# A decoder block's cross attention: the value mix in quarters of TensorE's array, and a subtraction moved to GpSimd

## The edit

The channels of the cross attention are put in order of heads on the host, so that head h has the channels 8h to 8h+7. The four heads of a chunk then have 32 channels next to each other, and the values of all heads fit in one 128x128 matrix: it is transposed once, and each chunk gives 32 output partitions of its own, instead of four products that are added up. The low part of the router's tokens is subtracted on GpSimd instead of VectorE.

```diff
-R_HM, R_WQ, R_WK, R_WV, R_WM, R_B = 0, XH, P + XH, 2 * P + XH, 3 * P + XH, 4 * P + XH
+XG = XH // XJ
+R_HM, R_GM = 0, XH
+R_WQ = R_GM + XG
...
+BY_HEAD = np.arange(P).reshape(XD, XH).T.reshape(P)
+def head_masks():
+
+    head = np.arange(P)[:, None] // XD
+    return np.concatenate([head == np.arange(XH)[None, :], head % XG == np.arange(XG)[None, :]], 1).astype(np.float32)
...
-    vbd = at("vbd", [P, XH, XK], WOH + 4 * KB)
+    vbd = at("vbd", [P, XG, XK], WOH + 4 * KB)
-    vbT = at("vbT", [P, 2, XJ, P], WOH + 8 * KB)
+    vbT = at("vbT", [P, 2, P], WOH + 8 * KB)
...
         def vtranspose(b):
             pe.wait_ge(vbd_ok, b + 1)
             pe.wait_ge(qx_ok, min(b + 2, B))
-            for j in range(XJ):
-                mm = pe.transpose(b_query[:, j * P:(j + 1) * P],
-                                  vbd[:, :, :].rearrange("p h k -> p (h k)")[:, j * P:(j + 1) * P], ident)
-            mm.then_inc(vbT_ps, 1)
+            pe.transpose(b_query[:, 0:P], vbd[:, :, :].rearrange("p h k -> p (h k)"), ident).then_inc(vbT_ps, 1)
...
             for j in range(XJ):
-                mm = pe.matmul(b_mix[:, :], vbT[:, b % 2, j, :], pxT[:, b % 2, j, :], start=(j == 0), stop=(j == XJ - 1))
+                own = slice(j * P // XJ, (j + 1) * P // XJ)
+                mm = pe.matmul(b_mix[own, :], vbT[:, b % 2, own], pxT[:, b % 2, j, :], start=True, stop=True)
             mm.then_inc(xv_ps, 1)
...
-            act.activation(vbT[:, b % 2, :, :], b_query[:, :].rearrange("p (j c) -> p j c", j=XJ),
-                           ACT.Copy).then_inc(vbT_ok, 1)
+            act.activation(vbT[:, b % 2, :], b_query[:, 0:P], ACT.Copy).then_inc(vbT_ok, 1)
...
-        def lo_h3T(b):
-            dve.wait_ge(h3T_ok, b + 1)
-            if b:
-                dve.wait_ge(z_ps, b)
-            dve.tensor_tensor(h3T_lo[:, :, :], h3T[:, :, :], h3T_hi[:, :, :].bitcast(F32),
-                              ALU.subtract).then_inc(h3T_lo_ok, 1)
-
...
-            if routes:
-                lo_h3T(fa)
...
-            pool.tensor_tensor(vbd[:, :, :], kvx[:, 1, b, :].unsqueeze(1).broadcast_to([P, XH, XK]),
-                               spread(hmask, XK), ALU.mult).then_inc(vbd_ok, 1)
+            pool.tensor_tensor(vbd[:, :, :], kvx[:, 1, b, :].unsqueeze(1).broadcast_to([P, XG, XK]),
+                               spread(gmask, XK), ALU.mult).then_inc(vbd_ok, 1)
...
+        def lo_h3T(b):
+            pool.wait_ge(h3T_ok, b + 1)
+            if b:
+                pool.wait_ge(z_ps, b)
+            pool.tensor_tensor(h3T_lo[:, :, :], h3T[:, :, :], h3T_hi[:, :, :].bitcast(F32),
+                               ALU.subtract).then_inc(h3T_lo_ok, 1)
+
...
-        for s in range(B):
+        for s in range(B + 2):
             for i in range(NT):
                 t = NT * s + i
-                if i == 0:
+                if i == 0 and s < B:
                     own_values(s)
-                pool.wait_ge(xrz_ok, t + 1)
-                pool.tensor_tensor(ex[:, t % 3, :, :], ex[:, t % 3, :, :], spread(xrz[:, t % 2, :], XK),
-                                   ALU.mult).then_inc(xn_ok, 1)
+                if s < B:
+                    pool.wait_ge(xrz_ok, t + 1)
+                    pool.tensor_tensor(ex[:, t % 3, :, :], ex[:, t % 3, :, :], spread(xrz[:, t % 2, :], XK),
+                                       ALU.mult).then_inc(xn_ok, 1)
                 if i == 0 and s + 1 < B:
                     own_keys(s + 1)
+                if i == 1 and s >= 2:
+                    lo_h3T(s - 2)
```

More of the change, by code:

```diff
@@ L77, in constants @@
     return c
-R_HM, R_WQ, R_WK, R_WV, R_WM, R_B = 0, XH, P + XH, 2 * P + XH, 3 * P + XH, 4 * P + XH
+XG = XH // XJ
+R_HM, R_GM = 0, XH
+R_WQ = R_GM + XG
+R_WK, R_WV, R_WM, R_B = R_WQ + P, R_WQ + 2 * P, R_WQ + 3 * P, R_WQ + 4 * P
 R_ALL = R_B + 4
-def head_mask():
-    return (np.arange(P)[:, None] % XH == np.arange(XH)[None, :]).astype(np.float32)
+BY_HEAD = np.arange(P).reshape(XD, XH).T.reshape(P)
+def head_masks():
+    head = np.arange(P)[:, None] // XD
+    return np.concatenate([head == np.arange(XH)[None, :], head % XG == np.arange(XG)[None, :]], 1).astype(np.float32)
 def weight_units():
@@ L262, in program @@
     hmask = cs[:, R_HM:R_HM + XH]
+    gmask = cs[:, R_GM:R_GM + XG]
     bank = [ctx.enter_context(nc.psum_tensor(f"bank{i}", [P, HID], F32)) for i in range(8)]
@@ L1711 @@
     column = lambda n: g[X + n].reshape(P, 1)
+    by_head = lambda n: g[X + n].reshape(P, -1)[BY_HEAD]
     ins = {
@@ L1714 @@
         "consts": constants(),
-        "small": _np.concatenate([head_mask(), g[X + "Wq"].T, g[X + "Wk"].T, g[X + "Wv"].T,
-                                  g[X + "Wm"].T, column("bq"), column("bk"), column("bv"), column("bm")], axis=1),
+        "small": _np.concatenate([head_masks(), by_head("Wq").T, by_head("Wk").T, by_head("Wv").T, g[X + "Wm"].T[BY_HEAD],
+                                  by_head("bq"), by_head("bk"), by_head("bv"), column("bm")], axis=1),
         "ctxT": g["ctx_4096"].transpose(0, 2, 1),
```

## The computation

```python
x = x + attn(layernorm(x))                      # 32 heads, the bulk of the work
x = x + xattn(layernorm(x), ctx, ctx, ...)      # the part that is changed
x = x + ffn(layernorm(x))                       # top-16 of 64 experts of rank 8

def xattn(query, key, value, ...):              # B, D, N, H, K = 8, 128, 512, 16, 32; HD = D // H = 8
    q = Wq @ query + bq;  k = Wk @ key + bk;  v = Wv @ value + bv
    k = einsum('bdn,nk->bdk', k, proj_k);  v = einsum('bdn,nk->bdk', v, proj_v)
    q, k, v = (t.reshape(b, HD, H, -1) for t in (q, k, v))   # channel c belongs to head c % 16
    prob = softmax(einsum('bdhn,bdhk->bhnk', q, k) / HD ** 0.5)
    x = einsum('bhnk,bdhk->bdhn', prob, v)
    return Wm @ x.reshape(b, HD * H, -1) + bm
```

## Where the time went without the edit

| | |
|---|---|
| time, median of three runs | 909.01 us (903.87 to 909.13) |
| the profiled execution, time and span | 907.87 us, 906.1 us |
| TensorE matmul (PE) | busy 857.1 us, 95% |
| VectorE (DVE) | busy 679.3 us, 75% |
| ScalarE (ACT) | busy 503.5 us, 56% |
| GpSimd (POOL) | busy 539.8 us, 60% |
| chain that ended last | PE 85%, DVE 9%, issue 3%, ACT 2%, POOL 1% |

### Profiler output for the unedited kernel

The page is one execution under the profiler, slowest core; times in us unless marked ns, Lnnn a source line. Parts: engine busy times, 40 slices in busy tenths (PEclk is TensorE's granted clock), DMA queues, the critical chain, the costliest instruction groups (busy, mean ns, idle before and its releaser), DMA issues.

```text
span 906.1 us, 15399 instructions
## 1 busy us (share of the span) xinstructions
PE 857.1 (95%) x4980; PEld 702.0 (77%) x4980; DVE 679.3 (75%) x1336; ACT 503.5 (56%) x1324; POOL 539.8 (60%) x536
## 2 busy tenths in 40 slices
PE   4799999999999999999999999999999967999996
PEld 3688888888888888888888888888888734666664
DVE  7636877678777868686878677777778768889964
ACT  2645666666565657565665666565665425444431
POOL 0446766767676768585866767676776526433210
PEclk9899999999999999999999999999999999999999
DMA  7401011001100110101011101100010000000000
GB/s 248 147 24 47 13 48 47 25 24 36 37 24 24 38 46 13 48 25 36 12 48 37 34 25 35 36 24 25 24 36 13 0 1 1 13 13 12 13 24 24
DMA packets 26783, 31.68 MB, mean 35 GB/s; under 512 B 2624, under 2 KB 15168, under 8 KB 26704
## 3 DMA queue, kind: packets, MB, share of 16 engines
q1 hardware_dynamic: 26704, 30.69, 11.3%
HBM read 28.59 MB, written 2.10 MB: 34 GB/s over the span
## 4 chain that ended last, share of the span: by engine, by line
PE 85%; DVE 9%; issue 3%; ACT 2%; POOL 1%; DMA 0%; SPq 0%; DVEq 0%; ACTq 0%; POOLq 0%
PE bank L540 6%; PE bank L538 6%; PE bank L539 6%; PE bank L605 6%; PE bank L606 6%; PE bank L595 6%; PE bank L580 6%; PE bank L568 6%; PE bank L499 4%; PE bank L501 3%; PE bank L500 3%; PE bank L549 3%; PE bank L557 3%; PE bank L589 3%; PE bank L751 2%
## 5 line engine op out<-in xcount | busy, mean ns | idle before, releaser
L1588 POOL TENSOR_TENSOR qr<-qs,cst 128x512 f32<-128x512 f32 x64 | 83.1, 1298 | 152.9 <-ACT qs L941 152.9
L538 PE MATMUL bank<-wq_hi,hT_hi 128*128 128x512 f32 x256 | 110.5, 432 | 0.0
L949 ACT ACTIVATE eq<-qs,qmx 128x128 f32<-128x128 f32 x256 | 99.7, 398 | 13.7 <-DVE qmx L1256 13.7
L941 ACT ACTIVATE qs<-bank 128x512 f32<-128x512 f32 x64 | 38.3, 598 | 123.0 <-PE bank L540 123.0
L605 PE MATMUL bank<-wo_hi,oF 128*128 128x512 f32 x256 | 104.8, 409 | 1.3 <-ACT oF L974 1.3
L1256 DVE TENSOR_REDUCE qmx<-qs 128x4 f32<-128x512 f32 x64 | 43.8, 685 | 77.5 <-ACT qs L941 77.5
L540 PE MATMUL bank<-wq_hi,hT_lo 128*128 128x512 f32 x256 | 101.7, 397 | 0.0
L606 PE MATMUL bank<-wo_lo,oF 128*128 128x512 f32 x256 | 101.4, 396 | 0.0
L539 PE MATMUL bank<-wq_lo,hT_hi 128*128 128x512 f32 x256 | 100.7, 394 | 0.0
L499 PE MATMUL bank<-wkv_hi,hT_hi 128*128 128x256 f32 x256 | 87.4, 342 | 8.2 <-ACT v L890 3.5
L1581 POOL TENSOR_TENSOR qswap<-qs,cst 128x256 f32<-128x256 f32 x128 | 91.6, 737 | 0.0
(11 more groups left out here) (187 smaller groups left out, 2398.6 us busy)
## 6 DMA issues: line engine op xcount, KB each, us to landing
raw<-in_Wq SPq DMA_DIRECT2D x32, 256.0 KB, 2.8
raw<-in_Wo SPq DMA_DIRECT2D x32, 256.0 KB, 2.7
xs<-in_x SPq DMA_DIRECT2D x8, 256.0 KB, 4.3
raw<-in_Wk SPq DMA_DIRECT2D x16, 128.0 KB, 2.3
raw<-in_Wv SPq DMA_DIRECT2D x16, 128.0 KB, 2.6
ctx_sb<-in_ctxT SPq DMA_DIRECT2D x4, 512.0 KB, 7.1
out_x<-fin SPq DMA_DIRECT2D x8, 256.0 KB, 2.0
raw<-in_AT SPq DMA_DIRECT2D x4, 256.0 KB, 2.7
```

Source lines behind the costliest of these rows:

```text
L538: pe.matmul(Qp[:, :], hi[c], wq_hi[k % 2][:, c, :], start=(c == 0), stop=False)
L949: op = act.activation(eq[:, g, :], qs[:, g, :], ACT.Exp, bias=qmx[:, g:g + 1], accum_out=qsm[:, g:g + 1])
```

## Measured

Faster: a run takes 0.64% less time than it did.

The changed kernel takes 903.68 us (median of 12 runs, 899.26 to 904.83), the kernel before 908.98 us (median of 12, 903.87 to 910.9). The ratio is 0.9936 with a 95% interval of 0.9923 to 0.995: about 5.8 us, or 0.64%, faster. That is inside the range of the prediction and on the side it forecast, but short of its sum of 9.5 us.

A forecast was written before the change was run, and what follows sets the result against it. The prediction took VectorE as the limit, with TensorE nearly full: 7 us from six rounds, about 1.5 from the first drained round and about 1 from the second, 9.5 us of 909.01, giving 900 us, range 892 to 908.

The forecast's parts named there:

- its sum of 9.5 us: Whole kernel: 7 us from six rounds, about 1.5 us in the first drained round, about 1 us in the second round.
- VectorE and TensorE are both nearly full, and relieving one of them alone would buy little.: Loop round of 17.56 us: waits almost wholly on VectorE, hardly a gap on TensorE, so relieving one alone buys little.
- About 1.0 us of the mix remains if the quarters run side by side.: Value mix on TensorE: four products fall from 3.44 us to about 1.0, 2.4 us less per round.
- The rival in which they run one after the other: Value mix quarters run serially: 917 us with costly shape switches, about 907 without extra cost; no separate chance given.
- the three transposes: Value transposes on TensorE: three of four go, saving 0.3 us by 12 matrix products busy for 1.8 us.
- VectorE stays the limit, at about 16.3 us a round, 1.2 us in each of six rounds.: Rounds that attend and route: VectorE loses 1.38 us per round but still sets the round; 7 us in all.
- ready just where the down product starts at present: Low part on GpSimd, some 1.1 us after the second normalised block: ready near 848.5, down product now starts at 848.66.
- About 1.5 us in the first drained round, about 1 us in the second round.: Gains outside the six rounds: 1.5 us where the mix stands alone on TensorE's way, 1 us in the second round.

## Review

### Why the prediction was right in its mechanism, and where 9.5 us became 5.8

The change takes 5.8 us off 909 (0.64%), because it relieves both engines that bound a round of the cross attention, and gives part of the gain back in two places: in five of the six rounds that attend and route, GpSimd delivers the low part 1.3 to 1.4 us too late, and in the drain, the last three rounds, TensorE runs some of its products at half its clock.

- *VectorE and TensorE are both nearly full, and relieving one of them alone would buy little.* Right, and shown. With the mix in quarters alone the steady rounds kept their 18.1 us, because VectorE needs that long: 16.67 us of work, 0.7 us of wait for ScalarE and short gaps between its instructions (907.03 us, ratio 0.9979). With the subtraction moved alone rounds 4 and 5 also kept 18.1 us, because TensorE was busy all the time, 18.10 of 18.10 us (910.19 us, ratio 1.0026). Only both together moved them.
- *About 1.0 us of the mix remains if the quarters run side by side.* Right: 1.06 us. With the same four products in one quarter of the array it was 3.62 us, so it is the separate quarters that do it. The step from the mix to the next product fell from 3.44 to 1.11 us, 2.3 us less for the 2.4 forecast. The rival in which they run one after the other did not come about. (For the three transposes the prediction's own row gives 0.45 us, 1.8 us by 12, and not 0.3; its sum does not use them.)
- *VectorE stays the limit, at about 16.3 us a round, 1.2 us in each of six rounds.* This is the step that failed; 7 us were forecast. The round that it started from, 17.56 us, was one of the last, which lack a normalisation of 0.46 us; rounds 3 to 5 take 18.1 us. They fell to 17.5, not by 1.2 but by 0.4 to 0.6 us each, because the subtraction came behind two other GpSimd instructions, took 1.27 us instead of 1.1, and the down product waited 1.30 us for it. The prediction had seen that it would be ready just where the down product starts at present, and still took VectorE for the limit, although a shorter mix brings TensorE there earlier. With the subtraction directly behind the first normalised block the wait went and the rounds took 16.77 us, 1.3 under before: VectorE's limit, as a further run showed that took 0.46 us off VectorE and brought them to 16.23. Round 2, where one stage is not yet at work, gained 2.35 us, more than its 1.2. The six rounds together gained 5.6 us of the 7 (the sum of the differences from round 2 to round 7).
- *About 1.5 us in the first drained round, about 1 us in the second round.* Both sizes were right: 14.01 to 12.54 us in the profile in which the clock held there (13.87 in the one in which it fell), and 1.0 us from the first block to the first residual (24.21 to 23.22 us).
- *What the sum left out: the drain behind it.* It had no term for the last two rounds, which have no mix. They grew from 20.2 to 22.3 us in one profile and to 23.9 in another, and in the first the drained round ahead of them lost its gain as well. GpSimd's slower subtraction (1.27 us against 0.69 on VectorE) costs 0.5 us in each of the two drained rounds that route: with the clock held, putting it back on VectorE there took the first drained round from 12.54 to 12.04 us and the rest from 20.68 to 20.20. The greater part is the clock. In the change TensorE was busy in 1.43 of the 3.5 us ahead of a product, and during that product the granted clock was 0.67 of full speed, a mix of the levels of 1.2 and 2.4 GHz; the kernel before was busy in 2.51 of 4.4 us there and kept 1.00. Transposes in TensorE's waits, whose results nobody reads, kept the clock at 1.00 through all products of the drain and gave 3.1 us back (900.11 against 903.68 us, ratios to before 0.9902 and 0.9936). The page "TensorE: Matmul & The Clock Gate" of the Trainium skill says in Part 1 that activity of the array releases a throttle and that without it the clock is 1.2 GHz; the traces agree, in that these transposes alone kept the full clock.

With the subtraction moved forward and the transposes in the drain the kernel takes 897.84 us (ratio 0.9863, 0.9843 to 0.9883), 12.5 us under before by the ratio; that is what the change was worth once both losses were stopped. What stays open is why the clock falls at one product in one execution and at another in the next, and by what the change makes the fall more frequent; shown is only that it fell among the products of the drain in both profiles of the change and in neither of the kernel before, where in one it fell behind the last product. With the quarters alone TensorE's work and longest waits in the last two rounds were those of the kernel before, and the granted clock there was still 0.83 against 1.00. The mean granted clock of whole executions lay at 0.985 to 0.989 in 11 of 12 runs of the change and in 7 of 42 of the kernel before, which suggests that the kernel before loses it there too, but more seldom. Of the 5.9 us between the two profiles 1.2 arose ahead of the rounds, where nothing was changed, so in that pair 4.7 us of the gain come from the rounds and the drain.

### What to carry to other kernels

Where two engines fill a round, take the new round as the longest of three: what is left on each of them, and the time until the moved work is done at its place in the third engine's fixed order. A moved instruction is worth nothing until its result is there when the sped-up engine asks for it. Read the length of a round from the middle of the loop, not from its last turns. And after shortening TensorE's work, look at the granted clock in the stretches where it now waits: a few transposes there cost nothing that showed here and were worth 3.1 us, more than half of the change's 5.8.

### What the runs showed of the hardware

Four float32 products of 128 rows and 32 output channels, each with a moving operand of its own, ran in 1.06 us in four different quarters of the array and in 3.62 us in the same one. The clock of TensorE fell to half in a drain whose single waits were at most about 2 us long, behind stretches in which it was busy for 1.43 of 3.50 us and for 0.86 of 2.00 us; the kernel before had a wait of 2.02 us there as well and kept 1.00. GpSimd took 2.08 us for a 128x512 subtraction and product with one number each per partition, which VectorE did in 0.46, but 1.27 us for a subtraction of two tensors, for which VectorE took 0.69 alone and up to 1.39 us in the rounds.
